# Cross-attention: keys and values computed first, in all eight PSUM banks, and the queries after them

**Profiler page.** The page is one execution under the profiler, slowest core; times in us unless marked ns, Lnnn a source line. Parts: engine busy times, 40 slices in busy tenths (PEclk is TensorE's granted clock), DMA queues, the critical chain, the costliest instruction groups (busy, mean ns, idle before and its releaser), DMA issues.

```text
span 55.5 us, 640 instructions; the slowest of 8 cores (54.7 to 55.5 us)
## 1 busy us (share of the span) xinstructions
PE 51.0 (92%) x243; PEld 42.0 (76%) x243; DVE 27.4 (49%) x40; ACT 22.2 (40%) x37; POOL 8.7 (16%) x12
## 2 busy tenths in 40 slices
PE   4969999699999999999999999999999999999900
PEld 3728774588888888888888899998888888888800
DVE  0008200938788599999555325333017081455830
ACT  4414005367773899944444043333161240400000
POOL 4000000000000000595099960000000000000000
PEclk9999999999999999999999999999999999999999
DMA  0299899999999989984000000000000000005582
GB/s 0 74 314 97 220 333 303 309 314 331 334 366 396 329 148 87 227 351 183 24 0 0 0 0 0 0 0 0 0 0 0 0 0 0 0 0 189 189 287 91
DMA packets 3153, 7.62 MB, mean 137 GB/s; under 512 B 464, under 2 KB 1232, under 8 KB 3152
## 3 DMA queue, kind: packets, MB, share of 16 engines
q1 hardware_dynamic: 3152, 7.61, 46.2%
HBM read 6.56 MB, written 1.05 MB: 137 GB/s over the span
## 4 chain that ended last, share of the span: by engine, by line
PE 77%; DMA 12%; SPq 2%; ACT 2%; DVE 1%; issue 1%
PE bank L279 22%; PE bank L281 22%; PE bank L280 22%; DMA xq_raw<-in_xT_Wq_dram 12%; PE bank L303 4%; PE bank L307 3%; PE bank L311 3%; SPq L120 2%; ACT xq_hi L158 2%; PE bank L364 2%; DVE out_rows L272 1%
## 5 line engine op out<-in xcount | busy, mean ns | idle before, releaser
L210 DVE TENSOR_TENSOR xq_lo<-xq_raw,xq_hi 128x384 fp32r<-128x384 f32 (+2 forms) x8 | 5.0, 671 | 5.0 <-ACT xq_hi L158 5.0
L158 ACT CAST xq_hi<-xq_raw 128x256 fp32r<-128x256 f32 (+3 forms) x6 | 4.0, 691 | 7.5 <-DMA xq_raw<-in_xT_Wq_dram 7.5
L210 DVE TENSOR_TENSOR v_lo<-bank,v_hi 128x512 fp32r<-128x512 f32 x4 | 2.8, 692 | 8.6 <-ACT v_hi L158 8.6
L279 PE MATMUL bank<-wv_hi,ck_hi 128*128 128x512 f32 x16 | 6.5, 403 | 0.0
L148 POOL TENSOR_TENSOR wv_lo<-wv_raw,wv_hi 128x512 fp32r<-128x512 f32 x2 | 3.0, 1518 | 21.3 <-ACT wv_hi L158 21.3
L281 PE MATMUL bank<-wv_hi,ck_lo 128*128 128x512 f32 x16 | 6.3, 392 | 0.0
L280 PE MATMUL bank<-wv_lo,ck_hi 128*128 128x512 f32 x16 | 6.2, 390 | 0.0
L279 PE MATMUL bank<-ck_hi 128*128 128x512 f32 x16 | 6.2, 389 | 0.0
L280 PE MATMUL bank<-ck_lo,ck_hi 128*128 128x512 f32 x16 | 6.2, 389 | 0.0
L281 PE MATMUL bank<-ck_hi,ck_lo 128*128 128x512 f32 x16 | 6.2, 389 | 0.0
L210 DVE TENSOR_TENSOR ck_lo<-ck_raw,ck_hi 128x1024 fp32r<-128x1024 f32 x4 | 4.9, 1226 | 1.4 <-ACT ck_hi L158 1.3
(11 more groups left out here) (49 smaller groups left out, 90.5 us busy)
## 6 DMA issues: line engine op xcount, KB each, us to landing
ck_raw<-in_cT_Wk_dram SPq DMA_DIRECT2D x4, 512.0 KB, 10.2
xq_raw<-in_xT_Wq_dram SPq DMA_DIRECT2D x2, 512.0 KB, 8.4
wv_raw<-in_Wv_dram SPq DMA_DIRECT2D x2, 512.0 KB, 12.8
x_rows<-in_x_dram SPq DMA_DIRECT2D x1, 1024.0 KB, 17.7
out_dram<-out_rows SPq DMA_DIRECT2D x3, 256.0 KB, 2.1
xq_raw<-in_xT_Wq_dram SPq DMA_DIRECT2D x3, 192.0 KB, 3.2
xq_raw<-in_xT_Wq_dram SPq DMA_DIRECT2D x1, 320.0 KB, 6.9
bv_rows<-in_bv_dram SPq DMA_DIRECT2D x1, 256.0 KB, 15.8
```

The costliest lines, as they stand in the source:

```text
L158: nc.scalar.copy(hi, raw).then_inc(done, 1)
L210: nc.vector.tensor_tensor(lo, raw, hi.bitcast(F32), ALU.subtract).then_inc(done, 1)
L279: nc.tensor.matmul(dst, a_hi, b_hi, start=first, stop=False, skip_group_check=begun_in_halves)
```

**Starting point.**

| what | value |
|---|---|
| time, median of 2 runs | 57.37 us (57.24 to 57.49) |
| the profiled execution's own time | 57.49 us |
| its span in the trace | 55.5 us |
| TensorE busy | 51.0 us (92%) |
| VectorE busy | 27.4 us (49%) |
| ScalarE busy | 22.2 us (40%) |
| GpSimd busy | 8.7 us (16%) |
| DMA moved | 7.62 MB |
| share of the chain that ended last | PE 77%, DMA 12% |

**Computes.**

```python
Q = jnp.einsum('bqd,de->bqe', text_embeds, Wq) + bq
K = jnp.einsum('bkd,de->bke', step_embeds, Wk) + bk
V = jnp.einsum('bkd,de->bke', step_embeds, Wv) + bv
scores = jnp.einsum('bqe,bke->bqk', Q, K)
attn = jax.nn.softmax(scores, axis=-1)
out = jnp.einsum('bqk,bke->bqe', attn, V)
return out + text_embeds
```

**Patch.** The context with Wk and the value weights are now loaded first, interleaved: the first chunk of the context in three pieces, then the first 256 KB chunk of Wv, and so on. Keys are accumulated in banks 0 to 3 and values in banks 4 to 7, chunk by chunk. Within a chunk come the twelve (for the first chunk: two halves and nine) matmuls of the keys and then those of the values: all four tiles in the first chunk, tiles 0 to 2 in the others. The queries follow, in the keys' banks, then the scores, with the last chunk of the first two score tiles put behind their first three chunks. Of value tile 3, chunks 1 to 3 come behind the scores, between the two transposes. The warm-up matmuls are 14 instead of 12.

```diff
--- before.py
+++ after.py
@@ -20,7 +20,7 @@
-WARMUPS = 12
+WARMUPS = 14
 def xattn_program(nc, x, xT_Wq, cT_Wk, Wv, bqk, bv, out):
@@ -77,27 +77,29 @@
         bank = [ctx.enter_context(nc.psum_tensor(f"bank{k}", [P, 512], F32)) for k in range(8)]
-        q_bank, v_bank, pT_bank = bank[0:4], bank[0:4], bank[0:2]
-        k_bank, s_bank, o_bank = bank[4:8], bank[4:8], bank[4:8]
+        k_bank, v_bank, q_bank = bank[0:4], bank[4:8], bank[0:4]
+        s_bank, pT_bank = [bank[4], bank[5], bank[6], bank[0]], [bank[1], bank[2]]
+        o_bank = [bank[3], bank[4], bank[5], bank[6], bank[0]]
...
-        xq_pieces = [(0, 0, HALF), (0, HALF, MIDDLE + P), (0, MIDDLE + P, COLS + D), (1, 0, MIDDLE), (1, MIDDLE, COLS + D)]
-        xq_pieces += [(c, 0, COLS + D) for c in range(2, DC)]
-
-
-        xq_act = [(0, P, HALF), (0, HALF, MIDDLE), None] + xq_pieces[3:]
-
-        xq_hi_at = [(2, 2), (3, 4), (5, 5), (6, 6)]
-
-
-        xq_loaded, ck_loaded, wv_loaded = sems("xq_loaded", len(xq_pieces)), sems("ck_loaded", DC), sems("wv_loaded", 2)
+        ck_pieces = [(0, 0, HALF), (0, HALF, MIDDLE + P), (0, MIDDLE + P, COLS + D), (1, 0, MIDDLE), (1, MIDDLE, COLS + D)]
+        ck_pieces += [(c, 0, COLS + D) for c in range(2, DC)]
+
+
+        ck_act = [(0, P, HALF), (0, HALF, MIDDLE), None] + ck_pieces[3:]
+
+        ck_hi_at = [(2, 2), (3, 4), (5, 5), (6, 6)]
+        LATE = TILES - 1
+
+
+        ck_loaded, wv_loaded, xq_loaded = sems("ck_loaded", len(ck_pieces)), sems("wv_loaded", DC), sems("xq_loaded", DC)
...
-        wq0_hi_done = sem("wq0_hi_done")
+        wk0_hi_done = sem("wk0_hi_done")
+        ck_hi_done, ck_lo_done = sem("ck_hi_done"), sem("ck_lo_done")
...
-        ck_hi_done, ck_lo_done = sem("ck_hi_done"), sem("ck_lo_done")
...
@@ -109,21 +111,33 @@
         out_pieces = [(k, 0, D, o_bank[k]) for k in range(TILES - 1)]
-        out_pieces += [(TILES - 1, 0, D // 2, o_bank[TILES - 1]), (TILES - 1, D // 2, D, bank[2])]
+        out_pieces += [(TILES - 1, 0, D // 2, o_bank[TILES - 1]), (TILES - 1, D // 2, D, o_bank[TILES])]
...
         @block.sync
         def _(sp):
-            for n, (c, first, last) in enumerate(xq_pieces):
-                sp.dma_start(xq_raw[:, c, first:last], xT_Wq[c, :, first:last]).then_inc(xq_loaded[n], 16)
+            def load_ck(n):
+                c, first, last = ck_pieces[n]
+                sp.dma_start(ck_raw[:, c, first:last], cT_Wk[c, :, first:last]).then_inc(ck_loaded[n], 16)
+
+            def load_wv(c):
+                sp.dma_start(wv_raw[:, c, :], Wv[:, c, :]).then_inc(wv_loaded[c], 16)
+
+            for n in range(3):
+                load_ck(n)
+            load_wv(0)
+            load_ck(3)
+            load_ck(4)
+            load_wv(1)
+            load_ck(5)
+            load_wv(2)
+            load_ck(6)
+            load_wv(3)
...
             for c in range(DC):
-                sp.dma_start(ck_raw[:, c, :], cT_Wk[c]).then_inc(ck_loaded[c], 16)
-            for h in range(2):
-                half = slice(h * DC // 2, (h + 1) * DC // 2)
-                sp.dma_start(wv_raw[:, half, :], Wv[:, half, :]).then_inc(wv_loaded[h], 16)
+                sp.dma_start(xq_raw[:, c, :], xT_Wq[c]).then_inc(xq_loaded[c], 16)
...
@@ -143,7 +157,7 @@
-            for c in range(DC // 2):
+            for c in (1, 2):
...
@@ -160,26 +174,31 @@
             def biased_hi_of(hi, raw, which, k, done):
...
-
-            for n, piece in enumerate(xq_act):
-                if piece is not None:
-                    c, first, last = piece
-                    act.wait_ge(xq_loaded[n], 16)
-                    hi_of(xq_hi[:, c, first:last], xq_raw[:, c, first:last], xq_hi_done)
+            def context_hi(n):
+                c, first, last = ck_act[n]
+                act.wait_ge(ck_loaded[n], 16)
+                hi_of(ck_hi[:, c, first:last], ck_raw[:, c, first:last], ck_hi_done)
+
+            def wv_hi_of(c):
+                act.wait_ge(wv_loaded[c], 16)
+                hi_of(wv_hi[:, c, :], wv_raw[:, c, :], wv_hi_done)
+
+            context_hi(0)
+            context_hi(1)
+            wv_hi_of(0)
+            context_hi(3)
+            context_hi(4)
+            wv_hi_of(1)
+            context_hi(5)
+            wv_hi_of(2)
+            context_hi(6)
+            wv_hi_of(3)
             for c in range(DC):
-                act.wait_ge(ck_loaded[c], 16)
-                hi_of(ck_hi[:, c, :], ck_raw[:, c, :], ck_hi_done)
+                act.wait_ge(xq_loaded[c], 16)
+                hi_of(xq_hi[:, c, :], xq_raw[:, c, :], xq_hi_done)
...
-            for k in range(DC):
-                act.wait_ge(q_done, k + 1)
-                biased_hi_of(q_hi[:, k, :], q_bank[k][:, :], 0, k, q_hi_done)
-
-            for c in range(DC):
-                act.wait_ge(wv_loaded[c * 2 // DC], 16)
-                hi_of(wv_hi[:, c, :], wv_raw[:, c, :], wv_hi_done)
-
             for k in range(DC):
...
@@ -192,17 +211,20 @@
-            values_hi(0)
+            for k in range(LATE):
+                values_hi(k)
+
+            for k in range(DC):
+                act.wait_ge(q_done, k + 1)
+                biased_hi_of(q_hi[:, k, :], q_bank[k][:, :], 0, k, q_hi_done)
             for k in range(TILES):
...
-            values_hi(1)
...
-            values_hi(2)
+            values_hi(LATE)
...
-            values_hi(3)
         @block.vector
         def _(dve):
@@ -215,30 +237,34 @@
             for n, first, last in ((1, MIDDLE, MIDDLE + P), (2, MIDDLE + P, COLS + D)):
-                dve.wait_ge(xq_loaded[n], 16)
-                nc.vector.tensor_copy(xq_hi[:, 0, first:last], xq_raw[:, 0, first:last]).then_inc(wq0_hi_done, 1)
-
-            for c in range(DC):
+                dve.wait_ge(ck_loaded[n], 16)
+                nc.vector.tensor_copy(ck_hi[:, 0, first:last], ck_raw[:, 0, first:last]).then_inc(wk0_hi_done, 1)
+
+            def context_lo(c):
...
-                dve.wait_ge(xq_hi_done, xq_hi_at[c][0])
-                lo_of(xq_lo[:, c, first:MIDDLE], xq_raw[:, c, first:MIDDLE], xq_hi[:, c, first:MIDDLE], xq_lo_done)
+                dve.wait_ge(ck_hi_done, ck_hi_at[c][0])
+                lo_of(ck_lo[:, c, first:MIDDLE], ck_raw[:, c, first:MIDDLE], ck_hi[:, c, first:MIDDLE], ck_lo_done)
...
-                    dve.wait_ge(wq0_hi_done, 2)
+                    dve.wait_ge(wk0_hi_done, 2)
...
-                    dve.wait_ge(xq_hi_done, xq_hi_at[c][1])
-                lo_of(xq_lo[:, c, MIDDLE:], xq_raw[:, c, MIDDLE:], xq_hi[:, c, MIDDLE:], xq_lo_done)
-
-            for c in range(DC):
-                dve.wait_ge(ck_hi_done, c + 1)
-                lo_of(ck_lo[:, c, :], ck_raw[:, c, :], ck_hi[:, c, :], ck_lo_done)
-
-            dve.wait_ge(bqk_loaded, 16)
-            for k in range(DC):
-                dve.wait_ge(q_hi_done, k + 1)
-                biased_lo_of(q_lo[:, k, :], q_bank[k][:, :], 0, k, q_hi[:, k, :], q_lo_done)
-            for c in range(DC // 2, DC):
+                    dve.wait_ge(ck_hi_done, ck_hi_at[c][1])
+                lo_of(ck_lo[:, c, MIDDLE:], ck_raw[:, c, MIDDLE:], ck_hi[:, c, MIDDLE:], ck_lo_done)
+
+            def wv_lo_of(c):
...
+
+            context_lo(0)
+            wv_lo_of(0)
+            for c in range(1, DC):
+                context_lo(c)
+            wv_lo_of(DC - 1)
+
+            for c in range(DC):
+                dve.wait_ge(xq_hi_done, c + 1)
+                lo_of(xq_lo[:, c, :], xq_raw[:, c, :], xq_hi[:, c, :], xq_lo_done)
+
+            dve.wait_ge(bqk_loaded, 16)
             for k in range(DC):
...
@@ -252,18 +278,21 @@
-            values_lo(0)
+            for k in range(LATE):
+                values_lo(k)
+
+            for k in range(DC):
+                dve.wait_ge(q_hi_done, k + 1)
+                biased_lo_of(q_lo[:, k, :], q_bank[k][:, :], 0, k, q_hi[:, k, :], q_lo_done)
             for k in range(TILES):
...
-            values_lo(1)
...
-            values_lo(2)
...
+            values_lo(LATE)
...
-            values_lo(3)
...
@@ -288,76 +317,68 @@
+            def value_part(k, c):
+                return product(v_bank[k][:, :], ck_hi[:, c, token_tile(k)], ck_lo[:, c, token_tile(k)],
+                               wv_hi[:, c, :], wv_lo[:, c, :], c == 0, c == DC - 1)
+
+            def wait_wv(c):
+                if c in (1, 2):
+                    pe.wait_ge(wv_lo_pool_done, c)
+                else:
+                    pe.wait_ge(wv_lo_dve_done, 1 if c == 0 else 2)
+
             for n, (first, last) in enumerate(((P, HALF), (HALF, MIDDLE))):
-                pe.wait_ge(xq_loaded[n], 16)
-                nc.tensor.matmul(q_bank[0][:, first - P:last - P], xq_raw[:, 0, weights(0)], xq_raw[:, 0, first:last],
+                pe.wait_ge(ck_loaded[n], 16)
+                nc.tensor.matmul(k_bank[0][:, first - P:last - P], ck_raw[:, 0, weights(0)], ck_raw[:, 0, first:last],
...
             for c in range(DC - 1):
...
-                pe.wait_ge(xq_hi_done, xq_hi_at[c][1])
```

(99 more changed lines are left out.)

**Outcome.** Slower: a run takes 2.1% more time than it did.

| | before | after |
|---|---|---|
| median of all executions | 58.21 us (12) | 60.03 us (13) |
| fastest execution | 57.02 us | 58.29 us |
| the profiled execution's own time | 57.49 us | 58.38 us |
| its slowest span | 55.5 us (core 3) | 56.5 us (core 7) |

The ratio after to before is 1.021, with a 95% interval of 1.012 to 1.030. It compares executions in which hardly any core's TensorE clock fell; the clock fell on some core in 10 of the 13 executions after, and so their median lies higher than this ratio says.

The account below looks back on a forecast made before the run. TensorE was taken to bound the kernel, so only its steady start counted: 9.5 to 10.2 us against 10.19, a gain of 0 to 0.7 us, about 0.3. Forecast 57.1 us, range 56.3 to 57.9.

Parts of the forecast that it names:

- the likeliest case: Whole kernel: a gain of 0 to 0.7 us, about 0.3; chance 0.72 for within 2%.
- That TensorE bounds the kernel, and that only the start of its steady work counts: TensorE never waits from 10.19 us in the old trace, so the end moves only by when unbroken full-speed work begins.
- When the value products can begin: After the first chunk's keys: value tile lands at 8.1 to 8.9 us, products begin at 9.5 to 10.2 us, against 10.19.
- what was estimated: Splits of the first value tile: about 0.6 us on ScalarE for its high half, about 0.6 us on VectorE for its low.
- What the early load costs the second chunk: Despite a 256 KB tile loaded ahead, the second chunk is ready in time behind twelve value matmuls of about 2.7 us.
- Behind that I expect no new wait.: After the start: exponentials end about 1.0 us after their last matmul starts, covered by about 2.4 us; scores hide query splits.
- The way to slower: First chunk done near 7 us, TensorE idles until 10, clock falls, twelve value matmuls cost 2.4 us more: 59.7 us.

**Why the prediction was wrong.**

The prediction was 57.1 us, between 56.3 and 57.9, with the likeliest case a small gain and 0.11 for slower by over 2%. The changed kernel took 60.03 us as the median of all 13 executions, against 58.21 us; its fastest took 58.29 us, against 57.02 us. By the comparison of executions in which the clock hardly fell it is 2.1% slower.

**The main cause.** The new order makes TensorE depend on two things that come late. First, its steady work now begins with value products that need a 256 KB tile of value weights. On the slowest core this tile came into use at 9.87 us, and the products began at 11.26 us, after 3.13 us of idle time; before, the latest core began at 10.19 us. Second, on four of the five cores that began early, the first query product waited 0.56 to 1.50 us for the keys' low halves, which VectorE and ScalarE make only after the last query chunk has been loaded and split. With the second chunk of the context put back ahead of the first value products, and key tile 0 split ahead of the last query chunk, the ratio to the kernel before fell from 1.021 to 0.997 (0.992 to 1.003). Nothing else of the change was undone in that run. How the 2% divide between the two waits stays open: the first edit alone gave 1.016 (1.004 to 1.027), which does not differ clearly from 1.021. The median of all lies further up than 2% since the clock fell on some core in 10 of the 13 executions; with both edits the median of all executions was 57.85 us, against 57.86 us before.

**That TensorE bounds the kernel, and that only the start of its steady work counts.** Half right. From that start to the start of the last matmul it took 42.21 us on the slowest core before, and 42.17 to 42.20 us on the four cores after that met no second wait, so order, banks and tail cost nothing by themselves. But this holds only where no wait follows.

**When the value products can begin.** This is the step that failed first. The tile was taken to land between 8.1 and 8.9 us, and the start to be 9.5 to 10.2 us. Measured over eight cores: tile in use at 7.41 to 9.87 us, start at 8.81 to 11.26 us. The mean start, 9.62 us, is what was there before (9.60 us), and the metric is the slowest core. This was not one unlucky execution: in three other traces of kernels with the tile this early the latest core began at 10.46, 11.34 and 11.44 us, and in the two with the second chunk ahead of it at 9.18 and 9.48 us. The splits took what was estimated, 0.62 and 0.69 us. The range was read from one core of one execution. That core was also not typical: its matmuls still stepped by 0.43 us at 8.4 us, so its first chunk ended late and it waited only 0.43 us, while the seven others waited 0.9 to 2.3 us for the second chunk.

The Trainium skill, "DMA: Bandwidth & Descriptors", section "Queues, rings and completion order", says that one transfer is spread over up to 16 rings; its section "Why a DMA increments its semaphore by 16 and not by 1" says that the data have landed only when all engines that take part have finished. No row here shows the single engines; the spread of the landings over the cores is what this case shows.

**What the early load costs the second chunk.** The prediction had the second chunk ready in time behind twelve value products, and it was: no core waited there. But in the kernel before with only this load moved, the second chunk's first product came at 10.21 to 12.85 us instead of 9.16 to 10.19 us, and the best of six executions took 60.90 us. The 0.8 us that 256 KB would take at some 310 GB/s was far too little: between 4 and 6 us the DMA engines moved 58 GB/s on core 0 of that run, and from 6 to 8 us 134 GB/s. Why they were so slow there is not shown.

**"Behind that I expect no new wait."** Wrong. Scores, exponentials and tail were looked at, and they did fit (though the last exponentials end 1.25 us after their last matmul starts, not 1.0 us); the passage from keys to queries was not. There the queries reuse the keys' banks, and the engines that free these banks work in program order behind the last 512 KB load of the queries. With 14 small constant matmuls put into the gap ahead of the first value products, the slowest core had started early, at 9.42 us, waited 1.13 us there, and had a span of 56.2 us.

**The way to slower.** The prediction named it: first chunk done early, TensorE idle until 10 us, the clock falls, and all twelve value products run at the slow step, 2.4 us more, 59.7 us. It gave 0.11 to slower by over 2% as a whole. In 10 of 13 executions of the changed kernel a core's mean clock was below 0.98. None of the 10 has a trace, but in the changed kernel with only key tile 0 split early one core has such a fall just behind this gap: there the slow level began 1.4 us after the products and lasted 3.4 us, and the last matmul came 1.6 us later. That is close to the distance from the changed kernel's executions in which every core kept its clock (58.3 to 58.4 us) to the median. That the idle time sets how often it happens is likely, but not shown. Of the changed kernel with 14 constant matmuls in the gap it was 2 of 6 executions; with these and key tile 0 split early 3 of 6; with key tile 0 split early alone 5 of 6; with both edits of the main cause 2 of 10; and of the kernel before 14 of 24, three of these with two cores at 0.86.

**What to carry to other kernels.**

Before work is put into a gap, look at that gap on every core: the metric is the slowest core, and starts that lay within 1.0 us of each other in one order of loads came 2.5 us apart in another. Before banks are reused, follow who frees them, in program order, back to the last load that stands ahead of it. A tile queued ahead of a needed one cost up to 3 us in the first microseconds here, where its bytes at the later rate would take 0.8 us; and a gap on TensorE can cost again, 1.6 us here, when the clock falls with it.

**What was not expected of the hardware.**

- In the traces the granted clock fell on single cores, and each time with an idle stretch of TensorE. After 3.35 us of idle time that ended at 11.34 us, the clock went to half (1.2 GHz) at 12.7 us and came back at 16.1 us; a matmul of 512 columns then stepped by 0.43 us instead of 0.23 us. After 1.84 us of idle time that ended at 27.97 us, it was at half from 29.2 to 32.6 us. With only the value tile's load moved in the kernel before, it fell on five cores; on the three with the longest idle stretches, 3.97, 5.04 and 5.93 us, it fell at 11.0 to 11.8 us, while TensorE still stood idle. After 2.83 us on another core of that run, and after 3.13 us in the changed kernel, it did not fall. So the length of the gap alone does not decide. The Trainium skill, "TensorE: Matmul & The Clock Gate", section "Why this matters for your kernels", advises against idle gaps between bursts of matmuls since the clock gate then returns to the lower level; the falls agree with it, and one of them stood behind a gap under 2 us.
- In the first microseconds a slow step can stand beside a granted clock of 1.00: on core 3 of the kernel before, the first chunk's matmuls stepped by 0.43 us from 7.2 to 9.3 us, with PEclk at 1.00 from 6 to 8 and from 8 to 10 us. There the step says more than the clock's row.
- With all eight cores loading, the DMA rate of core 7 was lowest just after the first pieces: 84 GB/s from 4 to 6 us, 170 from 6 to 8, 271 from 8 to 10 and 380 from 10 to 12 us. The kernel before had 110, 304, 303 and 306 on core 3. The rate from 4 to 6 us was the lowest of these four on all eight cores before and on five of eight after. A small tile that is needed at once falls into this stretch.
